# GpSimd's head and mask products at other times, and a quad's weighing moved within TensorE's order, in a two-layer decoder

## The chip, the cores and the metric

One Trainium2 chip, all 8 cores. Each of the four batch elements is computed by two cores. Each of the two computes the first layer for all 512 tokens and the second layer for its own half of them, every second token. Nothing passes between cores. The metric is the device time of the slowest core in microseconds, and of several runs the median.

## What is computed

The reference, cut to the parts that the change lies in or beside. x is 4 x 512 x 128; the context is 4 x 32 x 128.

```python
# layer 0: state space mixer, a memory with a strided convolution over x, quantized feed-forward
x = LN(x + mamba(x))
x = LN(x + memory(ctx, x))
x = LN(x + bitlinear(silu(bitlinear(x, w_gate)) * bitlinear(x, w_up), w_down))   # each input quantized per token
# layer 1
x = LN(x + causal_attention(x))             # 16 heads of width 8
Q = x @ wq.T + bq; K = ctx @ wk.T + bk; V = ctx @ wv.T + bv     # cross attention, 32 keys, 16 heads
scores = where(mask == 0, -1e-9, Q K.T / sqrt(8))
x = LN(x + softmax(scores) V @ wo.T + bo)
x = LN(x + shared(x) + sum over top 2 of 8 experts)
```

## The kernel before

Each engine has an order written out by hand, and semaphores tie the orders together. A wait stops everything behind it on its engine. The tokens lie in NT = 4 tiles of 128, handled as two halves of two tiles; a core's own tokens are NU = 2 tiles in layer 1.

**GpSimd's list** (lines 369 to 431). After the mixer it computes the reciprocal roots of the layer norms (`rstd_of`, L386), each on request of DVE. Behind those of the second norm stand two products for the cross attention, which spread a vector over heads and multiply by a head mask: `kblk` (L407, 128 x 512, waits for `kcol_ready`) and `vblk` (L410, 128 x 512, waits for `vrow_ready`). TensorE reads kblk at L1100, behind a wait for all four tiles of the hidden layer, and vblk at L1275, in the cross attention. Then come the two roots of the third norm, and behind them the mask products `mbias` (L417 and L420, four of 128 x 512, two for each own tile), which wait for `mq_sb` and are read by DVE at L846 in the cross attention. Last come the causal masks of the probabilities of quads 0 to 2 (L428), four products for each quad.

**DVE in the feed-forward part** (L762 to L804). For each half: apply the norm (L644), largest magnitude (L767), scale (L768, two columns), reciprocal (L769), quantize (L771 for each tile, L773), factors for the gate (`gsc`, L774 and L775, two columns each, written with a step of two). Then, for each half, gate times up (L783, waits for `g_act`, which ScalarE raises by one for each of the four Silu tiles `gact`), its maximum (L787), quantize again (L789 to L794). After the down projection it makes the third norm: L799, statistics, and x3 by L644, two tiles for each half. `x_ready[2]` counts these tiles. TensorE transposes each x3 tile as it comes (L1122) and projects keys and queries (L1113).

**The attention.** The 16 heads are 4 quads; a head of a quad sits in a group of 32 rows of TensorE. `PLACES` lists 36 fillings of three PSUM banks in turn: for each quad eight score tiles (4 heads x 2 own tiles, `fill`, L1139), from which DVE takes the row maxima (L815, `drained`), and one place in which the maxima are transposed (L1143 two filler products, then a wait for the quad's last drain, then L1146) and added to the queries (L820). With these TensorE forms the scores again, turned (L1152): `turned_later(g)` for three key tiles, `turned_first(g, pair)` for the first one, each waiting for `exp_done` of the four banks it overwrites. ScalarE exponentiates them (L436, tiles `decay_mem` and `hid_mem`), GpSimd masks them, and `weigh(g)` (L1185, 32 products) multiplies with the values and waits for `live_pool`. The three-bank ring makes each `fill(p)` wait until place p - 3 is drained. Loop L1207 interleaves quad g's scores with the turned scores of quad g - 1 and the weighing of quad g - 2. `warm` products (L913, L1143, L1222) compute nothing that is used.

Of the kernel before, what the change touches and what calls it, by code (L numbers as in the profile page):

```python
# [16 lines left out]
P = 128  # L17
NT = T // P
# [71 lines left out]
def decoder(nc, a, shapes, out):  # L90
    with ExitStack() as ctx:
# [60 lines left out]
        warm = sb("warm", [P, T], BF16)  # L152
# [132 lines left out]
        x_ready = [sem(f"x{k}_ready") for k in range(1, 7)]  # L285
# [7 lines left out]
        g_act = sem("g_act")  # L293
# [11 lines left out]
        filled, drained = sem("filled"), sem("drained")  # L305
# [29 lines left out]
        def place_bank(p):  # L335
            return bank[p % 3]
# [31 lines left out]
        @block.gpsimd  # L368
        def _(pool):
            pool.memset(warm[:], 1.0).then_inc(warm_ready, 1)  # L370
            pool.memset(minus_half[:], -0.5).then_inc(pool_set, 1)
            pool.memset(magic[:, 0:1], MAGIC).then_inc(pool_set, 1)
            pool.memset(magic[:, 1:2], -MAGIC).then_inc(pool_set, 1)
            pool.memset(gpad[:], 0.0).then_inc(pool_set, 1)
            pool.memset(vpad[:], 0.0).then_inc(pool_set, 1)
            pool.wait_ge(pool_set, 5)

            for s in range(2):
                for hg in range(2):
                    pool.memset(vpad[:, :, 8 * hg + 4 * s:8 * hg + 4 * s + 4, 16 + s:17 + s], 1.0).then_inc(pool_set, 1)  # L380
            pool.memset(far[:], 0.0).then_inc(pool_set, 1)
            pool.memset(smax[:], 0.0).then_inc(smax_set, 1)

            def rstd_of(k, half, tt):
                pool.wait_ge(var_ready[k - 1], half + 1)
                pool.tensor_tensor(rstd[:, k - 1, tt], var[:, k - 1, tt], minus_half[:, tt],  # L386
                                   ALU.pow).then_inc(rstd_ready[k - 1], 1)


            pool.wait_ge(b_ready, 1)  # L390
            for t in range(NT):
                pool.wait_ge(dec_ready, t + 1)
                pool.tensor_tensor(bt[:, t], dec[:, t], bs[:, None, t * P:(t + 1) * P].broadcast_to([P, 4, P]),  # L393
                                   ALU.mult).then_inc(bt_ready, 1)
            pool.wait_ge(z_act, 2)
            for t in range(NT):
                if t == NT - 1:
                    rstd_of(1, 0, slice(0, 2))
                pool.wait_ge(ya_ready, t + 1)
                pool.tensor_tensor(ya[:, :, t * P:(t + 1) * P], ya[:, :, t * P:(t + 1) * P],  # L400
                                   zs[:, :, t * P:(t + 1) * P], ALU.mult).then_inc(yg_ready, 1)
            rstd_of(1, 1, slice(2, 4))
            for half in range(2):
                rstd_of(2, half, slice(2 * half, 2 * half + 2))

            pool.wait_ge(kcol_ready, 1)
            pool.tensor_tensor(kblk[:], kcol[:, None].broadcast_to([P, H, CTX]),  # L407
                               hmask[:, :, None].broadcast_to([P, H, CTX]), ALU.mult).then_inc(kv_blk, 1)
            pool.wait_ge(vrow_ready, 1)
            pool.tensor_tensor(vblk[:], vrow[:, None].broadcast_to([P, 4, D]), vmask[:], ALU.mult).then_inc(kv_blk, 1)  # L410
            for half in range(2):
                rstd_of(3, half, slice(2 * half, 2 * half + 2))

            pool.wait_ge(vrow_ready, 1)
            pool.wait_ge(mq_sb, 2)
            for u in range(NU):
                pool.tensor_tensor(mbias[:, u], bias_scores[:].rearrange("p (h k) -> p h k", k=CTX),  # L417
                                   mkeep[:, None, u].broadcast_to([P, H, CTX]), ALU.mult).then_inc(mbias_ready, 1)
                pool.wait_ge(mbias_ready, 2 * u + 1)
                pool.tensor_tensor(mbias[:, u], mbias[:, u], mfill[:, None, u].broadcast_to([P, H, CTX]),  # L420
                                   ALU.add).then_inc(mbias_ready, 1)
            arrived(pool, "pack_sel")
            live = live_as(live_bits.bitcast(I32))
            for g in range(POOL_QUADS):
                for i, diagonal in enumerate(diagonals(g)):
                    pool.wait_ge(exp_done, 4 * g + i + 1)
                    bits = diagonal.bitcast(I32)
                    pool.tensor_tensor(bits, bits, live[i], ALU.mult).then_inc(live_pool, 1)  # L428
            for k in (4, 5, 6):
                for u in range(NU):  # L430
                    rstd_of(k, u, slice(u, u + 1))
# [474 lines left out]
        def _(pe):  # L906
# [225 lines left out]
            def fill(p):  # L1132
                kind, g, u, i = PLACES[p]
                dst = place_bank(p)
                if p >= 3:
                    pe.wait_ge(drained, p - 2)
                if kind == "s":
                    keys = (u + 1) * Q
                    mmul(dst[:, 0:keys], q1[group(i, GROUP), g // 2, g % 2, u * P:(u + 1) * P],  # L1139
                         kT[group(i, GROUP), g // 2, 0:keys], start=True, stop=True).then_inc(filled, 1)  # L1140
                else:
                    for _ in range(2):
                        mmul(dst, warm[:, 0:P], warm[:], start=True, stop=True)  # L1143
                    pe.wait_ge(drained, LAST_SCORES[g] + 1)
                    for u in range(NU):
                        last = turn(dst[:, u * P:(u + 1) * P], smax[:, g, u], ident[:])  # L1146
                    last.then_inc(filled, 1)
# [19 lines left out]
            def turned_first(g, pair):  # L1167
                pe.wait_ge(exp_done, 4 * g + pair + 1)
                for i in (2 * pair, 2 * pair + 1):
                    last = turned(g, i, 0)  # L1170
                last.then_inc(st_ps, 1)
# [35 lines left out]
            for g in range(1, QUADS):  # L1207
                first = 9 * g - 1
                if g == 2:
                    pe.wait_ge(k_sb, 3)  # L1210
                    pe.wait_ge(q_sb, 3)
                for p in range(first, first + 5):
                    fill(p)
                turned_later(g - 1)
                fill(first + 5)
                fill(first + 6)
                turned_first(g - 1, 0)
                fill(first + 7)
                turned_first(g - 1, 1)
                pe.wait_ge(drained, first + 6)  # L1220
                for _ in range(2):
                    mmul(place_bank(first + 8), warm[:, 0:P], warm[:], start=True, stop=True)  # L1222
                fill(first + 8)
                if g >= 2:
                    weigh(g - 2)
            fill(len(PLACES) - 1)
            turned_later(3)
            turned_first(3, 0)
# [236 lines left out]
```

## Time and profile before

| | us |
|---|---|
| runs | 181.83, 183.45, 192.69 (median 183.45) |
| the profiled execution | 182.41 |
| its slowest core's span (core 1) | 180.6 |
| spans of the eight cores | 177.0 to 180.6 |
| PE busy in that span | 151.0 |
| DVE busy | 89.6 |
| ScalarE busy | 68.1 |
| GpSimd busy | 36.1 |

The span is from a core's first to its last instruction; the execution's own time holds 1.8 us more around it. Busy times of the engines overlap. The spans tell nothing of which engine's work the end hangs on; for that the chain and the timeline are read.

### The profile page before, as it was taken

The page shows a single profiled execution, that of the slowest core. Times are in us where ns is not written, and L with a number is a line of the kernel's source. Part 1 is how long each engine was busy: PE and PEld are TensorE (multiplying, and loading weights), DVE is VectorE, ACT ScalarE, POOL GpSimd, SP SyncE. Part 2 cuts the span into 40 slices and gives each one's busy share as a digit, 9 for nine tenths or more (in the row PEclk, how much of TensorE's full clock was granted, in tenths as well). Part 3 has the DMA queues.
Part 4 walks back from the last instruction along what each step waited for, and adds up shares of the span by engine and source line. Part 5 has one row for each costly group of instructions (what it writes and reads, how often), then busy time and mean ns, then how long its engine had stood idle before and what let it go on. Part 6 is the DMA issues. An engine that isn't in the chain of part 4 may idle for free.

```text
span 180.6 us, 3020 instructions; the slowest of 8 cores (177.0 to 180.6 us)
## 1 busy us (share of the span) xinstructions
PE 151.0 (84%) x1174; PEld 96.9 (54%) x1174; DVE 89.6 (50%) x280; ACT 68.1 (38%) x130; POOL 36.1 (20%) x54
## 2 busy tenths in 40 slices
PE   0578987999996767768998999789887899999990
PEld 0225543768772323335452454455356489999990
DVE  0082457754449986843466746231596443121224
ACT  2069394740000454603243506151126149323220
POOL 8100074014307000490005415000200200000002
PEclk9999996699999999978999999988999999999997
DMA  5999999400000000000000000000000000000001
GB/s 132 234 302 311 323 347 330 189 4 4 0 0 0 0 0 0 4 0 0 0 2 5 0 0 4 0 4 0 0 0 0 0 4 2 0 0 4 0 0 29
DMA packets 2656, 10.08 MB, mean 56 GB/s; under 512 B 433, under 2 KB 1105, under 8 KB 2258
## 3 DMA queue, kind: packets, MB, share of 16 engines
q1 hardware_dynamic: 2498, 9.62, 17.1%
q10 hardware_dynamic: 144, 0.26, 0.5%
q8 instruction: 9, 0.15, 0.4%
q14 instruction: 5, 0.04, 0.1%
HBM read 9.75 MB, written 0.13 MB: 55 GB/s over the span
## 4 chain that ended last, share of the span: by engine, by line
PE 64%; DVE 14%; DMA 7%; ACT 6%; issue 3%; POOL 2%; SPq 1%; POOLq 0%; DVEq 0%; ACTq 0%
PE bank L1318 9%; PE bank L1300 9%; DMA s_pack_out<-in_pack_out 7%; PE bank L1139 7%; PE bank L913 4%; PE bank L1152 4%; PE bank L1185 3%; PE bank L1113 3%; ACT decay_mem L436 3%; DVE x L644 3%; POOL rstd L386 2%; PE bank L988 2%; DVE hid_mem L783 2%; PE bank L991 1%; ACT hq_mem L436 1%
## 5 line engine op out<-in xcount | busy, mean ns | idle before, releaser
L815 DVE CUSTOM_DVE_ANT_0 level_mem<-bank,s_pack_sel 128x256 bf16<-128x256 f32 (+1 forms) x32 | 16.7, 556 | 17.0 <-PE bank L1139 16.9
L386 POOL TENSOR_TENSOR rstd<-var,minus_half 128x2 f32<-128x2 f32 (+1 forms) x12 | 7.5, 624 | 85.9 <-DVE var L638 85.7
L913 PE MATMUL bank<-warm 128*128 128x512 bf16 x84 | 21.9, 394 | 1.2 <-DVE bsuf L732 1.2
L436 ACT ACTIVATE level_mem<-bank 128x512 f32<-128x512 f32 (+2 forms) x30 | 12.7, 436 | 22.8 <-PE bank L1300 16.9
L1318 PEld LDWEIGHTS bank<-experts,level_mem 128*128 128x128 f32 x144 | 18.6, 191 | 1.1 <-ACT level_mem L436 0.2
L1318 PE MATMUL bank<-experts,level_mem 128*128 128x128 f32 x144 | 18.9, 276 | 0.0
L1300 PE MATMUL bank<-x5T,experts 128*128 128x256 f32 x72 | 18.5, 382 | 0.0
L1139 PE MATMUL bank<-chan_mem 32*128 32x256 f32 (+1 forms) x64 | 17.5, 528 | 0.6 <-DVE smax L815 0.6
L436 ACT ACTIVATE decay_mem<-bank 128x896 f32<-128x896 f32 (+1 forms) x12 | 9.2, 820 | 15.0 <-PE bank L1152 13.4
L896 DVE SCALAR_TENSOR_TENSOR hq_mem<-bank,gates,hq_mem 128x128 f32<-128x128 f32 x16 | 5.6, 350 | 18.7 <-PE bank L1318 18.7
L1300 PEld LDWEIGHTS bank<-x5T,experts 128*128 128x128 f32 x72 | 12.4, 191 | 1.5 <-ACT x5T L436 0.5
L913 PEld LDWEIGHTS bank<-warm 128*128 128x128 bf16 x84 | 8.1, 101 | 8.4 <-DVE bsuf L732 1.3
L1152 PE MATMUL bank<-conv_mem,chan_mem 32*128 32x192 f32 (+3 forms) x128 | 9.8, 324 | 2.2 <-ACT decay_mem L436 1.3
L918 PE MATMUL bank<-xT,w_in 128*128 128x512 f32 x8 | 5.9, 902 | 6.6 <-DMA w_in<-in_w_in 6.6
L428 POOL TENSOR_TENSOR decay_mem<-decay_mem,s_pack_sel 128x384 int32<-128x384 int32 x6 | 5.9, 1004 | 23.3 <-ACT decay_mem L436 23.3
L1152 PEld LDWEIGHTS bank<-conv_mem,chan_mem 32*128 32x128 f32 x128 | 6.0, 184 | 7.5 <-ACT decay_mem L436 6.2
L393 POOL TENSOR_TENSOR decay_mem<-decay_mem,token_mem 128x512 f32<-128x512 f32 x4 | 5.5, 1404 | 18.5 <-ACT decay_mem L436 18.5
L661 DVE SCALAR_TENSOR_TENSOR conv_mem<-bank,s_pack_conv,conv_mem 128x511 f32<-128x511 f32 (+2 forms) x6 | 4.4, 747 | 9.7 <-ACT conv_mem L436 9.6
L1139 PEld LDWEIGHTS bank<-chan_mem 32*128 32x128 f32 x64 | 5.7, 183 | 4.2 <-DVE smax L815 3.1
L918 PEld LDWEIGHTS bank<-xT,w_in 128*128 128x128 f32 x8 | 2.3, 297 | 9.3 <-issue 9.3
L633 DVE BATCH_NORM_STATS2 stats<-bank 128x6 f32<-128x128 f32 x12 | 3.2, 292 | 5.8 <-PE bank L1053 1.9
L400 POOL TENSOR_TENSOR level_mem<-level_mem,chan_mem 128x256 f32<-128x256 f32 x4 | 2.9, 724 | 13.6 <-DVE level_mem L723 13.6
(239 smaller groups left out, 271.8 us busy)
## 6 DMA issues: line engine op xcount, KB each, us to landing
experts<-in_w SPq DMA_DIRECT2D x3, 1536.0 KB, 22.8
s_pack_ffn<-in_pack_ffn SPq DMA_DIRECT2D x1, 768.0 KB, 9.9
s_pack_cross<-in_pack_cross SPq DMA_DIRECT2D x1, 748.0 KB, 14.7
s_pack_lev<-in_pack_lev SPq DMA_DIRECT2D x1, 576.0 KB, 12.1
s_pack_mem<-in_pack_mem SPq DMA_DIRECT2D x1, 560.0 KB, 13.7
s_pack_att<-in_pack_att SPq DMA_DIRECT2D x1, 512.5 KB, 16.3
s_pack_out<-in_pack_out SPq DMA_DIRECT2D x1, 448.0 KB, 13.1
s_pack_bc<-in_pack_bc SPq DMA_DIRECT2D x1, 320.0 KB, 7.6
```

The costliest lines, as they stand in the source:

```text
L386: pool.tensor_tensor(rstd[:, k - 1, tt], var[:, k - 1, tt], minus_half[:, tt], ALU.pow).then_inc(rstd_ready[k - 1], 1)
L393: pool.tensor_tensor(bt[:, t], dec[:, t], bs[:, None, t * P:(t + 1) * P].broadcast_to([P, 4, P]), ALU.mult).then_inc(bt_ready, 1)
L428: pool.tensor_tensor(bits, bits, live[i], ALU.mult).then_inc(live_pool, 1)
L436: return nc.scalar.activation(out_, in_, func, **kw)
L815: V.tensor_tensor_reduce(out=masked_scores[:, p % 4, 0:keys], in0=place_bank(p)[:, 0:keys], in1=tri_q[:, T - keys:], scale=1.0, scalar=NEG ...
L896: V.scalar_tensor_tensor(out=moe[:, e % 2, u], in0=source, scalar=gates[:, u, e - 1:e], in1=moe[:, (e - 1) % 2, u], op0=ALU.mult, op1=ALU. ...
L913: mmul(bank[free][:], warm[:, 0:P], warm[:], start=True, stop=True)
L918: mmul(bank[c][:], w_in[:, c * P:(c + 1) * P], xT[:], start=True, stop=True).then_inc(xz_ready, 1)
L1139: mmul(dst[:, 0:keys], q1[group(i, GROUP), g // 2, g % 2, u * P:(u + 1) * P], kT[group(i, GROUP), g // 2, 0:keys], start=True, stop=True). ...
L1152: return mmul(bank[4 + i][:, lo:lo + w], kT[group(i, GROUP), g // 2, t * P:(t + 1) * P], q2[group(i, GROUP), g, t * OWN:Q], start=True, st ...
L1300: last = mmul(dst[:, c * Q:(c + 1) * Q], experts[:, e, lo:lo + P], x5T[:], start=True, stop=True)
L1318: last = mmul(bank[2 + 2 * (e % 2) + u][:, 0:P], act_h[:, e % 2, c, u * P:(u + 1) * P], experts[:, e, FF + c * P:FF + (c + 1) * P], start= ...
```

## The change

Three waits on GpSimd: kblk also waits for the first of the four Silu tiles (`g_act` 1), vblk for the third (`g_act` 3), and the mbias products for all four x3 tiles in place of `vrow_ready` (which had been met long before). In TensorE's loop over quads 1 to 3 the weighing of quad g - 2 and the two filler products go from their places around the last score to the place between the scores `first + 6` and the first turned scores of key tile 0. The fillers are written to the bank of the place `first + 7` in place of `first + 8`. No instruction that computes is added or taken away, and no DMA is touched.

```diff
             pool.wait_ge(kcol_ready, 1)
+            pool.wait_ge(g_act, 1)
             pool.tensor_tensor(kblk[:], kcol[:, None].broadcast_to([P, H, CTX]),
                                hmask[:, :, None].broadcast_to([P, H, CTX]), ALU.mult).then_inc(kv_blk, 1)
             pool.wait_ge(vrow_ready, 1)
+            pool.wait_ge(g_act, 3)
             pool.tensor_tensor(vblk[:], vrow[:, None].broadcast_to([P, 4, D]), vmask[:], ALU.mult).then_inc(kv_blk, 1)
             for half in range(2):
                 rstd_of(3, half, slice(2 * half, 2 * half + 2))
 
-            pool.wait_ge(vrow_ready, 1)
+            pool.wait_ge(x_ready[2], NT)
             pool.wait_ge(mq_sb, 2)
...
                 turned_later(g - 1)
                 fill(first + 5)
                 fill(first + 6)
+                if g >= 2:
+                    weigh(g - 2)
+                pe.wait_ge(drained, first + 5)
+                for _ in range(2):
+                    mmul(place_bank(first + 7), warm[:, 0:P], warm[:], start=True, stop=True)
                 turned_first(g - 1, 0)
                 fill(first + 7)
                 turned_first(g - 1, 1)
-                pe.wait_ge(drained, first + 6)
-                for _ in range(2):
-                    mmul(place_bank(first + 8), warm[:, 0:P], warm[:], start=True, stop=True)
                 fill(first + 8)
-                if g >= 2:
-                    weigh(g - 2)
```

## Rows read from the trace of the kernel before

**Rows 1.** List of cores: time from first to last instruction, mean granted clock

```profile
core 1: 180.6 us, clock 0.956
...
core 5: 179.5 us, clock 0.970
```

**Rows 2.** Page, the chain that ended last, by engine

```profile
PE 64%; DVE 14%; DMA 7%; ACT 6%; issue 3%; POOL 2%; SPq 1%; POOLq 0%; DVEq 0%; ACTq 0%
```

**Rows 3.** Timeline, core 1 (start, us, engine, line, operation, count), quantizing the input

```profile
55.88 1.05 POOL L407 TENSOR_TENSOR kblk<-kcol,s_pack_cross 128x512 f32<-128x512 f32 x1
56.26 0.69 DVE L768 TENSOR_SCALAR amax<-amax 128x2 f32<-128x2 f32 x1
56.88 1.26 POOL L410 TENSOR_TENSOR vblk<-vrow,s_pack_cross 128x512 f32<-128x512 f32 x1
...
57.18 1.24 DVE L771 TENSOR_SCALAR xqf<-x,ainv 128x128 f32<-128x128 f32 x2
...
60.14 0.17 DVE L768 TENSOR_SCALAR amax<-amax 128x2 f32<-128x2 f32 x1
...
60.54 0.48 DVE L771 TENSOR_SCALAR xqf<-x,ainv 128x128 f32<-128x128 f32 x2
```

**Rows 4.** Timeline, core 1, the first Silu tile and the DVE steps after it

```profile
60.35 0.69 ACT L436 ACTIVATE gact<-bank,gsc 128x512 f32<-128x512 f32 x1 [0.76 <-PE bank L1075]
...
61.06 0.29 DVE L773 TENSOR_SCALAR xq<-xqf 128x256 bf16<-128x256 f32 x1
61.27 0.22 DVE L774 TENSOR_SCALAR gsc<-amax,wscale 128x2 f32<-128x2 f32 x1
```

**Rows 5.** Timeline, core 1, third norm: GpSimd and the x3 tiles

```profile
74.01 0.69 POOL L386 TENSOR_TENSOR rstd<-var,minus_half 128x2 f32<-128x2 f32 x1 [15.87 <-DVE var L638]
...
75.36 0.60 DVE L644 TENSOR_SCALAR x<-xqf,mv,rstd 128x128 f32<-128x128 f32 x2
...
76.21 1.26 POOL L417 TENSOR_TENSOR level_mem<-wtmp,mkeep 128x512 f32<-128x512 f32 x1
76.28 2.62 DVE L644 TENSOR_SCALAR x<-xqf,mv,rstd 128x128 f32<-128x128 f32 x2 [0.33 <-POOL rstd L386]
...
77.55 1.26 POOL L420 TENSOR_TENSOR level_mem<-level_mem,mfill 128x512 f32<-128x512 f32 x1
```

**Rows 6.** One stretch, core 1, then 5 (third from last: granted clock); their first drains

```profile
79.50:82.50 3.00, 3.00 (x11) 2.37 (x10) 0.00 (x0) 0.96 (x3) 1.80 (x2) 0.50 0.00 0
...
79.50:82.50 3.00, 3.00 (x22) 2.28 (x20) 0.00 (x0) 2.04 (x5) 2.16 (x2) 1.00 0.00 0
...
84.14 0.42 DVE L815 CUSTOM_DVE_ANT_0 level_mem<-bank,s_pack_sel 128x256 bf16<-128x256 f32 x1 [5.24 <-PE bank L1139]
...
82.82 0.42 DVE L815 CUSTOM_DVE_ANT_0 level_mem<-bank,s_pack_sel 128x256 bf16<-128x256 f32 x1 [3.57 <-PE bank L1139]
```

**Rows 7.** Chain of core 1 in order of time (start, us, what), quads 1 and 2

```profile
96.68 1.11 PE bank L1139 x5
...
98.53 0.60 PE bank L1143 x2
...
101.90 0.48 PE bank L1152 x2
...
103.46 0.54 PE bank L1222 x2
104.00 1.05 PE bank L1139 x2
105.05 1.22 PE bank L1185 x32
106.28 0.63 PE bank L1139 x4
```

**Rows 8.** Timeline, core 1: scores before the turned ones, GpSimd's mask, a drain beside it

```profile
100.68 1.08 PE L1139 MATMUL bank<-chan_mem 32*128 32x512 f32 x4
...
94.67 1.97 POOL L428 TENSOR_TENSOR decay_mem<-decay_mem,s_pack_sel 128x384 int32<-128x384 int32 x2 [13.29 <-ACT decay_mem L436]
...
95.09 0.69 DVE L815 CUSTOM_DVE_ANT_0 level_mem<-bank,s_pack_sel 128x512 bf16<-128x512 f32 x1
```

## The prediction

> **What bounds the kernel.** I read the list of cores first, then the chain that ended last, then the timeline of the slowest core around each edited line, and at last the granted clock by stretches. The list of cores [rows 1] is there to see that the time is the slowest of eight cores doing the same work: core 1 ends at 180.6 us and core 5 at 179.5, and the profiled execution's own time of 182.41 is 1.8 above core 1's span. The chain [rows 2] says that nothing but order and dependence bounds it: it changes engine all the time, PE has 64% of it, DVE 14%, POOL 2%. So an edit counts only where it shortens this chain, and GpSimd's own busy time counts for nothing. What GpSimd does to others can count.
>
> That is what the timeline shows at two places, in the same form on all eight cores. At the first, DVE quantizes the input of the feed-forward part, two halves with the same instructions. In the second half L768 takes 0.17 and the pair L771 0.48. In the first half, while GpSimd runs kblk (55.88 to 56.93) and vblk (56.88 to 58.14), they take 0.69 and 1.24, and each ends just behind the end of the product beside it [rows 3]. At the second place the first pair of L644 takes 0.60, and the next pair takes 2.62 while two mbias products of 1.26 each run [rows 5]. A DVE instruction there waits until the whole GpSimd product is over, and GpSimd's second product, issued at 77.55, came in between the two L644 that stood one behind the other.
>
> **Part 1, kblk and vblk out of the first place.** Saved: 0.69 - 0.17 = 0.52 and 1.24 - 0.48 = 0.76, together 1.28. All of it is on the path: these DVE steps follow each other without a gap up to L783, and what runs beside them (PE's fillers) ends earlier. Where do the products go? kblk now waits for the first Silu of the gate, which runs from 60.35 to 61.04, so it starts near 61.10 in old times (a start counted from the same chain, which all moves up together). There DVE is in L773 (61.06 to 61.35), with L774 (61.27), L775 and L783 behind [rows 4]. L774 is of L768's kind, a tensor_scalar of two columns from SBUF to SBUF. If it is held as L768 was, kblk gets in when L773 leaves at about 61.30 and L774 ends just behind it, at 61.30 + 1.05 = 62.35, in place of 61.49: 0.9 given back, since L775 and L783 stand behind it and the chain to the second gate goes on through L783. GpSimd got between two waiting L644, so it may get between L773 and L774. Ends of this price: 0, if L774 is over before or is not held, and 1.1, all of kblk and its start. I take 0.9, by the nearest row, L768, and keep 0 as a rival because two things differ in L774: its output has a step, and GpSimd has to win against a DVE that is already busy.
>
> The Trainium skill, SBUF — State Buffer, section "Who interferes with whom", says that VectorE and GpSimd share a pair of SBUF ports which the first to issue holds for its whole instruction, that tensor_scalar can use them, and that tensor_reduce or an instruction with one SBUF input outside the two-port modes does not. Its VectorE: DVE Perf Modes, section "What auto-detection actually checks", asks for even outer counts and for no step of one, so by it L774 can be held and the sum would come to 178.9; if the step spared L774, it would come to 178.0. That held instructions end with the product, the trace agrees (56.95 against 56.93); no row shows the case of a step.
>
> vblk now waits for the third Silu, about 66.4, and runs beside L783, which reads a bank and one SBUF tile, and L787, a reduction. Neither form is slowed anywhere I can see: the nearest row is L815, also a bank and one SBUF tile, which takes 0.69 beside GpSimd's mask of 0.98 each [rows 8]. 0, with 1.26 as its far end. Queued behind the two new waits on GpSimd is only the reciprocal root for x3, and GpSimd was idle for 15.87 us ahead of it [rows 5]. The PE that reads kblk waits for the fourth hidden tile too, which needs three later Silus. No DMA and no SP queue is touched.
>
> **Part 2, mbias behind x3.** The pair of 2.62 becomes 0.60: 2.02 saved, and PE's transposes wait for exactly this pair; three fillers issued before them keep PE until about the same time, so I count 2.0. The four products now run for some 5 us while DVE is idle (3.57 to 5.24 of idle ahead of the first L815 [rows 6]) and may overlap the first L815, which by [rows 8] costs 0 (far end 1.26). Behind them on GpSimd is only the mask of quad 0, at 94.67. mbias is read long after attention.
>
> **Part 3, the clock.** Behind the stall TensorE's clock falls on some cores and on others not: core 1 is granted 0.50 (1.2 GHz) from 79.5 to 82.5, core 5 keeps 1.00 (2.4 GHz), both after PE had waited for L644. The first L815 therefore comes after 5.24 us of idle on core 1 and after 3.57 on core 5 [rows 6]: 1.67 is the price of that fall. With the 2 us hole gone PE has hardly a gap there. I take it that core 1 wins its 1.67 back (ends 0 and 1.67).
>
> **Part 4, the weighing.** In quad 2 the scores before the turned ones end at 101.76, and the turned scores start at 101.90 behind the exponential [rows 7, 8]. That wait is 0.14 long, while the weighing takes 1.22 [rows 7]. So it cannot be hidden there, and its old place hid something: in quad 1, with no weighing, PE finishes three scores side by side in 1.11 (96.68 to 97.79) and then waits 0.74 for the drain of the last. Old order from 101.76: up to the fillers at 103.46, then 0.54, last score 1.05, weighing 1.22, next two scores 0.63, end 106.91. New order: weighing 1.22, fillers 0.54, turned scores and a score 1.56 (103.46 - 101.90), last score with the next two beside it 1.11, wait 0.74: 5.17, end 106.93. Difference 0. In quad 3 there are no next scores, and the maxima's filler of 0.54 lies in the wait: old 0.14 + 1.56 + 0.54 + 1.05 + 1.22 + 0.54 = 5.05, new 1.22 + 0.54 + 1.56 + 1.05 + 0.74 = 5.11. In quad 1 the two fillers now begin in the 0.14: -0.14. Sum -0.06, taken as 0. Ends: -2.4, both weighings hidden whole, and +1.5, the wait of 0.74 added in two quads.
>
> **The sum.** On any core: -1.28 + 0.9 - 2.0 + 0 = -2.4. Core 5, which has no fall to win back, goes to 179.5 - 2.4 = 177.1. Core 1 goes to 180.6 - 2.4 - 1.67 = 176.5. Core 5 is then the slowest, and with 1.8 around the span the run takes 178.9. That is 3.5 under the profiled execution and 4.55 under the median of 183.45, which I take as the same kernel with an ordinary scatter of about 0.8 on each side (181.83 was the lowest).
>
> **Rivals.**
> - L774 is not held (its step, or kblk waits until DVE's small steps are over). For it: DVE is there first. Against it: the two L644. Part 1 then brings its whole 1.28: 178.0.
> - The clock still falls near x3 on a late core. For it: core 1 fell. Against it: the hole is gone, and core 5 kept 2.4 GHz even with it. Core 1 then ends at 178.2, a run of 180.0; core 5 with a fall of its own at 178.8, a run of 180.6.
> - The weighing costs: the bare waits are added and nothing overlaps, +1.5, 180.4.
> - The weighing is hidden whole after all, as if PE stood idle for the exponentials: -2.4, 176.5. The 0.14 speaks against it.
> - Slower than before: PE's bare waits at the ends of quads, added to the wait for L820, let the clock fall on the slowest core inside the score stage. For it: the stage is where PE's time is the chain's time, so a fall is paid in full. Against it: the new order adds only 0.74 of bare wait to a quad. By core 1's price three falls are 3 x 1.67 = 5.0, a run of 178.9 + 5.0 = 183.9. It decides from 3.5 us, a little over two falls, and is over 2% slower only from about 4.3 falls on.
> - That the change does not do what it says: the mbias products could hold L815 as they held L644. +1.3, inside the range.
>
> **How the numbers follow.** Forecast 0.45, own range 178.2 to 179.7; L774 not held 0.25; clock still falling 0.16; weighing costs, or L815 held, 0.06; weighing hidden 0.04; slower 0.04. A measurement of this kernel can tell about 2% from no change, 3.7 us: faster means under about 179.7 against the median, or under 178.8 against the profiled time. Of the forecast three quarters lie under such a line (0.32 with its scatter), of the second case nearly all (0.24), of the hidden weighing all 0.04, of the others nothing: 0.60 faster, 0.36 the same, 0.04 slower. The range takes in L774 free with the scatter below, and the falls of the clock above: 176.8 to 181.0; outside it are the hidden weighing and the slower case.
>
> **What would show it.** Right: L768 at 0.17 and L771 at 0.48 in both halves; both L644 pairs at 0.60; L774 near 1.0, beginning while kblk runs; fillers, then turned scores, with L1185 ending at about the old place less the shift; no clock under 1.00 between x3 and the first scores on core 1. Wrong: L774 at 0.22; a PE wait at the exponentials well over 0.14; L815 over 0.69; L783 longer beside vblk; a score stage that is shorter or longer by more than 0.5.

## The result, and the profile after

| | before | after |
|---|---|---|
| runs, us | 181.65, 181.83, 183.45, 192.69 | 176.20, 177.12, 177.43, 182.18 |
| median, us | 182.64 | 177.28 |
| the profiled execution, us | 182.41 | 176.20 |
| its slowest core's span, us | 180.6 (core 1) | 174.4 (core 0) |

The ratio leaves out the runs of 182.18, in which one die was granted a lower clock, and of 192.69, far above the others. One more run of the kernel after took 176.89. The ratio is 0.9704, 95% interval 0.9625 to 0.9782: 3.0% faster. The forecast of 178.9 stood against the profiled execution, which came at 176.20, 2.7 below it. The range was 176.8 to 181.0: the median of 177.28 lies in it, the profiled execution 0.6 below.

Each core's span is cut at events that all versions have. The cores repeat one another within 0.02 us, except where TensorE's clock falls. "Fall" below means that: a granted clock of 0.50 (1.2 GHz) for some us in place of 1.00 (2.4 GHz).

| stretch, us | before | after |
|---|---|---|
| statistics of the 2nd norm to the first gate-times-up (L783, now L785) | 7.37 | 6.89 |
| on to the first drain (L815, now L817) | 20.94 on three cores, 22.6 to 23.6 on five with a fall | 18.92 on all |
| on to the first L820 (now L822) | 7.92 | 7.92 |
| three quads, from each L820 to the next | 7.32 + 8.31 + 7.74 = 23.37 (two cores 24.8, fall) | 6.54 + 7.48 + 7.08 = 21.10 on all |
| last L820 to the softmax denominators (`rden`) | 7.37 on three, 8.8 to 9.0 on five with a fall | 9.0 on five, 10.0 to 10.1 on three, all with a fall |
| on to the end | 56.4 | 56.4 |

From the second norm to the end the mean of the eight cores went from 125.81 to 120.60, 5.2 less: 0.48 from GpSimd's first place, 2.02 from x3, 1.18 from the falls near x3 that are gone, 2.63 from the quads (2.27, and the two falls there), less 1.09 given back by falls in the last stretch.

Four views of the kernel after follow. The list of cores, slowest and fastest:

```profile
core 0: 174.4 us, clock 0.961
...
core 7: 171.7 us, clock 0.979
```

The page of the profile: granted clock in 40 slices of core 0's span (tenths; 9 is 90% or more), and the chain by engine.

```profile
PEclk9999997599999999999999999659999999999999
...
PE 66%; DVE 14%; DMA 7%; ACT 4%; issue 4%; SPq 2%; POOL 1%; POOLq 0%; DVEq 0%; ACTq 0%
```

The chain is of the kind of before [rows 2]; GpSimd's share fell from 2% to 1%, ScalarE's from 6% to 4%. The clock dips in the 7th and 8th slice, and in the 26th and 27th (109 to 118 us); near x3, at 74 to 80 us, nothing dips.

The timeline of core 0, DVE and GpSimd (start, us, engine, line, operation, count; in brackets the idle time before it and what ended it):

```profile
55.34 0.17 DVE L770 TENSOR_SCALAR amax<-amax 128x2 f32<-128x2 f32 x1
...
55.74 0.48 DVE L773 TENSOR_SCALAR xqf<-x,ainv 128x128 f32<-128x128 f32 x2
...
58.98 1.07 POOL L408 TENSOR_TENSOR kblk<-kcol,s_pack_cross 128x512 f32<-128x512 f32 x1 [3.99 <-ACT gact L438]
...
59.07 1.01 DVE L776 TENSOR_SCALAR gsc<-amax,wscale 128x2 f32<-128x2 f32 x1
...
65.06 1.41 DVE L785 SCALAR_TENSOR_TENSOR hid_mem<-bank,gsc,gact 128x512 f32<-128x512 f32 x2 [0.58 <-ACT gact L438]
65.11 1.27 POOL L412 TENSOR_TENSOR vblk<-vrow,s_pack_cross 128x512 f32<-128x512 f32 x1 [5.05 <-ACT gact L438]
...
74.87 0.60 DVE L646 TENSOR_SCALAR x<-xqf,mv,rstd 128x128 f32<-128x128 f32 x2 [0.33 <-POOL rstd L386]
...
79.04 0.42 DVE L817 CUSTOM_DVE_ANT_0 level_mem<-bank,s_pack_sel 128x256 bf16<-128x256 f32 x1 [3.56 <-PE bank L1141]
...
79.47 1.27 POOL L422 TENSOR_TENSOR level_mem<-level_mem,mfill 128x512 f32<-128x512 f32 x1
...
79.73 0.42 DVE L817 CUSTOM_DVE_ANT_0 level_mem<-bank,s_pack_sel 128x256 bf16<-128x256 f32 x1
```

Read against [rows 3, 4, 5]: the two steps that took 0.69 and 1.24 beside kblk and vblk are at 0.17 and 0.48. kblk now holds the step L776 (L774 of before): 1.01 in place of 0.22, ended with kblk at 60.05 to 60.08. The x3 pair is at 0.60 in place of 2.62. Gate times up beside vblk (1.41) and the drain beside a mask product (0.42) are not slowed.

The chain of core 0 in order of time, quad 2 (start, us, what):

```profile
95.87 1.22 PE bank L1187 x32
97.09 0.54 PE bank L1223 x2
97.63 0.41 PE bank L1154 x2
98.05 0.02 PE bank L1141
98.07 0.22 PE bank L1154 x3
98.28 0.43 PE bank L1141 x2
...
99.49 0.69 PE bank L1141 x2
100.18 0.54 PE bank L1145 x2
```

Here is the surprise. From the end of the ordinary scores (95.87) to the next filler (100.18) it takes 4.31; in the kernel before the same way took 5.15 (101.76 to 106.91 [rows 7]). Weighing and fillers cost what they cost before, 1.22 and 0.54. Behind them the chain spends 1.08 in turned scores (L1154) and scores (L1141), 97.63 to 98.71, then waits 0.78 for the row maxima of one place, and spends 0.69 on the place that needed its bank. Before, it was 1.56 for the turned block with one place of scores, and 1.05 for the last place alone [rows 7]. The turned block itself is hardly shorter, as the timeline of the same core shows:

```profile
98.75 0.37 PE L1154 MATMUL bank<-conv_mem,chan_mem 32*128 32x256 f32 x1
```

Its last product ends at 99.12, 1.50 behind 97.63. But three places of scores now run beside it in place of one, and DVE begins with the first of them before it is over.

The granted clock (third from last) of core 0 around the tail's fall: length, then busy time of PE, PEld, DVE, ACT, POOL:

```profile
106.77:110.18 3.41, 1.83 (x28) 1.06 (x26) 1.17 (x5) 1.29 (x3) 0.61 (x2) 1.00 0.00 0
110.18:112.66 2.48, 2.04 (x12) 1.08 (x16) 1.25 (x3) 1.80 (x3) 0.00 (x0) 0.50 0.00 0
112.66:117.12 4.46, 4.46 (x65) 2.63 (x66) 0.45 (x2) 0.60 (x1) 0.00 (x0) 0.51 0.01 4
```

TensorE had been busy 1.83 of 3.41 us, waiting in turn for the last maxima, for L822 and for an exponential, when it went to 1.2 GHz. The last 64 weighing products then ran at that level.

### The profile page after: what moved, and what is told of

Read it like the earlier page. It is cut to its first block, busy times and chain, and to the rows that moved or that the text cites. A ratio compares the mean times of both kernels' runs of the same rounds, so it can differ in the third digit from the quotient of the medians.

```text
span 174.4 us, 3022 instructions; the slowest of 8 cores (171.7 to 174.4 us)
## 1 busy us (share of the span) xinstructions
PE 148.9 (85%) x1174; PEld 96.6 (55%) x1174; DVE 86.8 (50%) x280; ACT 68.0 (39%) x130; POOL 36.6 (21%) x54
## 4 chain that ended last, share of the span: by engine, by line
PE 66%; DVE 14%; DMA 7%; ACT 4%; issue 4%; SPq 2%; POOL 1%; POOLq 0%; DVEq 0%; ACTq 0%
PE bank L1320 9%; PE bank L1302 9%; DMA s_pack_out<-in_pack_out 7%; PE bank L1141 7%; PE bank L1154 4%; PE bank L915 4%; PE bank L1187 4%; PE bank L1115 3%; PE bank L990 2%; DVE x L646 2%; DVE hid_mem L785 2%; DVE stats L635 1%; PE bank L993 1%; ACT hq_mem L438 1%; SPq L356 1%
## 5 line engine op out<-in xcount | busy, mean ns | idle before, releaser
L817 DVE CUSTOM_DVE_ANT_0 level_mem<-bank,s_pack_sel 128x256 bf16<-128x256 f32 (+1 forms) x32 | 16.5, 555 | 13.7 <-PE bank L1141 13.6
L915 PE MATMUL bank<-warm 128*128 128x512 bf16 x84 | 21.2, 385 | 1.2 <-DVE bsuf L734 1.2
L1141 PE MATMUL bank<-chan_mem 32*128 32x256 f32 (+1 forms) x64 | 16.3, 521 | 1.0 <-DVE smax L817 1.0
L438 ACT ACTIVATE decay_mem<-bank 128x896 f32<-128x896 f32 (+1 forms) x12 | 9.2, 820 | 11.6 <-PE bank L1154 10.1
L1154 PE MATMUL bank<-conv_mem,chan_mem 32*128 32x192 f32 (+3 forms) x128 | 10.2, 342 | 1.6 <-ACT decay_mem L438 1.1
L920 PE MATMUL bank<-xT,w_in 128*128 128x512 f32 x8 | 6.6, 1002 | 5.3 <-DMA w_in<-in_w_in 5.3
L1154 PEld LDWEIGHTS bank<-conv_mem,chan_mem 32*128 32x128 f32 x128 | 6.6, 192 | 4.9 <-ACT decay_mem L438 2.0
L1141 PEld LDWEIGHTS bank<-chan_mem 32*128 32x128 f32 x64 | 6.2, 184 | 4.3 <-DVE smax L817 3.3
L438 ACT ACTIVATE hid_mem<-bank 128x512 f32<-128x512 f32 x8 | 4.8, 598 | 4.9 <-PE bank L1154 4.9
## 6 DMA issues: line engine op xcount, KB each, us to landing
s_pack_lev<-in_pack_lev SPq DMA_DIRECT2D x1, 576.0 KB, 10.1
```

What stands on the lines that cost most here:

```text
L438: return nc.scalar.activation(out_, in_, func, **kw)
L817: V.tensor_tensor_reduce(out=masked_scores[:, p % 4, 0:keys], in0=place_bank(p)[:, 0:keys], in1=tri_q[:, T - keys:], scale=1.0, scalar=NEG ...
L915: mmul(bank[free][:], warm[:, 0:P], warm[:], start=True, stop=True)
L920: mmul(bank[c][:], w_in[:, c * P:(c + 1) * P], xT[:], start=True, stop=True).then_inc(xz_ready, 1)
L1154: return mmul(bank[4 + i][:, lo:lo + w], kT[group(i, GROUP), g // 2, t * P:(t + 1) * P], q2[group(i, GROUP), g, t * OWN:Q], start=True, st ...
```

## The experiments

All are ratios to the kernel before on the same chip. Kernels are described as edits of before or of after.

**Which half brings what.** First, the changed GpSimd waits with TensorE's old order:

```diff
 # in the kernel after
-                if g >= 2:
-                    weigh(g - 2)
-                pe.wait_ge(drained, first + 5)
-                for _ in range(2):
-                    mmul(place_bank(first + 7), warm[:, 0:P], warm[:], start=True, stop=True)
...
+                pe.wait_ge(drained, first + 6)
+                for _ in range(2):
+                    mmul(place_bank(first + 8), warm[:, 0:P], warm[:], start=True, stop=True)
                 fill(first + 8)
+                if g >= 2:
+                    weigh(g - 2)
```

> Only the three waits on GpSimd; TensorE's order as before. Theory: the gains ahead of attention are GpSimd's alone. From the second norm's last statistics to the first L783-type product 6.89 us (before 7.37), from the last x3 pair to the first score drain 4.17 (before 6.19, or 7.86 where the clock falls), no fall of the clock there; the three quads as before, 7.33 + 8.31 + 7.74 = 23.38. Time: 2.5 less than before on a core without a fall, 4.2 less on one with: about 179.0. Rival A: the clock came back only because everything lay elsewhere in the run; then some cores show 5.8 from x3 to the first drain. Rival B: part of the attention's gain comes from GpSimd's new times; then the quads fall below 23.38.

Measured: 0.9747 (0.964 to 0.9854), median 177.91 against 181.55. First stretch 6.89, to the first drain 18.91, no fall there on any core; quads 7.32 + 8.31 + 7.74 (one core 24.8 in all, with a fall); last stretch 7.37 on five cores, 9.0 on three. So the waits alone bring 3.6 us: 0.48, 2.02, and the falls near x3.

Second, the kernel before with the new order and the old GpSimd waits (the diff above, the other way round, in the kernel before):

> Only TensorE's new order; GpSimd's waits as before. Theory: the quads take 6.54 + 7.48 + 7.08 = 21.10, 2.3 less than before, and everything ahead is as before (7.37; 7.86 or 6.19 behind x3). Time: 2.3 less than before if the stretch after quad 3 keeps its 7.4 to 9.0 us, about 180.4; if the new order is what makes the clock fall longer there (10.0 on some cores), only 1.3 less, about 181.4. Rival, the prediction's own step: the order changes nothing, quads 23.3, time as before.

Measured: 0.9938 (0.99 to 0.9975), 180.46 against 181.55. Quads 6.54 + 7.48 + 7.08, as in the kernel after: 2.27 less. The x3 stall stands, with a fall behind it on four cores. The last stretch has a fall on all eight cores, four of them at 10.0 to 10.2, a mean of 9.54 against 8.31. 2.27 gained less 1.23 given back is 1.0; the median shows 1.1.

**Weighing or fillers?** Two kernels that each move one of the two. The fillers alone, in the kernel before:

```diff
                 fill(first + 6)
+                pe.wait_ge(drained, first + 5)
+                for _ in range(2):
+                    mmul(place_bank(first + 7), warm[:, 0:P], warm[:], start=True, stop=True)
                 turned_first(g - 1, 0)
                 fill(first + 7)
                 turned_first(g - 1, 1)
-                pe.wait_ge(drained, first + 6)
-                for _ in range(2):
-                    mmul(place_bank(first + 8), warm[:, 0:P], warm[:], start=True, stop=True)
                 fill(first + 8)
```

> Order before, except that the two full-width filler products go from between the turned scores and the last score to ahead of the turned scores; the weighing stays behind the last score. Theory: full-width products kept the last score from running beside the turned ones, and ahead they cover part of the waits for the exponentials. Quad 1 takes 6.54, quad 2 about 7.6, quad 3 about 7.0: 2.2 less than before, nearly all of the gain. Rival, the weighing hides the exponentials: quad 1 6.54 but quads 2 and 3 within 0.1 of before (8.31 and 7.74), 0.8 less in all.

Measured: 0.9866 (0.978 to 0.9951), 179.94. Quads 6.53 + 7.53 + 6.95 = 21.01. The chain of its core 1, quad 2 (L1219 are the fillers, L1185 the weighing):

```profile
98.33 0.54 PE bank L1219 x2
98.86 0.41 PE bank L1152 x2
...
100.14 0.68 PE bank L1139 x2
100.83 1.23 PE bank L1185 x32
102.05 0.63 PE bank L1139 x4
102.68 0.54 PE bank L1143 x2
```

4.35 from the end of the ordinary scores (98.33) to the next filler (102.68), against 5.15 before and 4.31 in the kernel after. The weighing stands at its old place, and the whole gain of the quads is there. The fall near x3 is there on four cores, the one in the last stretch on five.

The weighing alone, in the kernel before:

```diff
                 fill(first + 6)
+                if g >= 2:
+                    weigh(g - 2)
                 turned_first(g - 1, 0)
...
                 fill(first + 8)
-                if g >= 2:
-                    weigh(g - 2)
```

> Order before, except that only the weighing is moved ahead of the turned scores; the fillers stay between the turned scores and the last score. Theory: quad 1 as before 7.33, quads 2 and 3 gain only what the second exponential cost, about 0.45 each: 7.85 and 7.3, 0.9 less in all. Rival, the weighing hides the exponentials and is the whole gain: 7.48 and 7.08, 1.5 less in all. The prediction's step: 8.3 and 7.8, nothing.

Measured: 1.0032 (0.9978 to 1.0087). Quads 7.32 + 8.34 + 7.95 = 23.61, 0.24 more than before. The sizes of the theory and of its rival were both missed; 8.3 and 7.8, set down for the prediction's step, come nearest to 8.34 and 7.95. Its chain, core 1, quad 2:

```profile
98.90 1.22 PE bank L1185 x32
...
101.19 0.43 PE bank L1152 x2
101.62 0.54 PE bank L1224 x2
102.16 1.11 PE bank L1139 x5
...
104.00 0.61 PE bank L1143 x2
```

98.90 to 104.00 is 5.10, and term by term it is the sum that I had made for the kernel after (5.17): 1.22, the turned block of 1.50 (forecast 1.56), 0.54, 1.11, and the wait of 0.74. That sum holds where the fillers stand between turned scores and last scores. It fails where they stand ahead of both. That the weighing had moved, and no exponential was waited for any more, made the turned block only 0.06 shorter.

**What do the fillers cost at either place?** The kernel before with the two fillers left out of loop L1207 (they compute nothing that is used):

```diff
 # in the kernel with the fillers alone moved
-                pe.wait_ge(drained, first + 5)
-                for _ in range(2):
-                    mmul(place_bank(first + 7), warm[:, 0:P], warm[:], start=True, stop=True)
```

> The kernel before, with the two full-width filler products between the turned scores and the last score left out and nothing in their place; the weighing at its old place. Theory: what matters is that no full-width product stands between the turned scores and the last score, so that those run side by side in different row groups; covering the exponentials' wait is worth nothing by itself. Quad 1 takes 6.3 us, quads 2 and 3 about 7.3 and 6.7 (fillers moved ahead: 6.53, 7.53, 6.95; before: 7.32, 8.31, 7.74). Rival: the gain needs the exponentials' wait to be covered; then leaving out saves only the fillers' own 0.54 a quad: 6.8, 7.8, 7.2. The clock may fall more, since TensorE has more gaps; the quads are read on cores without a fall there.

Quads 6.53 + 7.53 + 6.95, to 0.01 those of the moved fillers; both sizes that I had set down were wrong. Its chain, core 1, quad 2:

```profile
95.41 0.48 PE bank L1152 x2
...
96.97 0.80 PE bank L1139 x2
97.77 1.23 PE bank L1185 x32
...
99.62 0.54 PE bank L1143 x2
```

The ordinary scores end at 95.27, so the way is 4.35 again. Between turned and last scores the fillers cost 0.79, 0.78 and 0.79 in the three quads, though two of them last 0.54: the other 0.25 is the last place of scores, 1.05 on the chain behind fillers and 0.80 without them, where it begins beside the turned block. Ahead of the turned scores they are free. 0.14 of their 0.54 is the wait for the first exponential. The other 0.40 is won back behind them: the turned block takes 1.28 on the chain, in place of 1.56 with a wait for the second exponential inside, and the last scores 0.68 in place of 0.80. No ratio is given, since its runs scattered (180.9 to 194.2). One of its cores was granted 0.50 for some 14 us in the attention, and its second quad took 12.03; whether the fillers would have prevented that is not shown.

**kblk one Silu tile later.** In the kernel after:

```diff
-            pool.wait_ge(g_act, 1)
+            pool.wait_ge(g_act, 2)
             pool.tensor_tensor(kblk[:], kcol[:, None].broadcast_to([P, H, CTX]),
```

> The changed kernel, with kblk waiting for the second Silu tile in place of the first, so that it starts about 0.6 later. Theory: it then runs beside a product that reads a bank and beside a reduction, holds nothing, and the two-column tensor_scalar that took 1.01 takes 0.22. From the second norm's statistics to the first product of the hidden tile 6.09 us (changed kernel 6.89), 0.8 less in all, about 176.5. Rival: what held the small instruction is not kblk but DVE's own queue or its step of two; then it stays near 1.0 and the stretch at 6.89. Second rival: kblk now holds the product beside it; the stretch is 6.09 but the way to x3 grows beyond 14.75.

Measured: 0.9675 (0.9644 to 0.9705), 175.57 against 181.3. First stretch 6.09 on every core, 0.80 less than in the kernel after. Timeline, core 0:

```profile
57.82 0.22 DVE L777 TENSOR_SCALAR gsc<-amax,wscale 128x2 f32<-128x2 f32 x1
57.95 1.40 DVE L785 SCALAR_TENSOR_TENSOR hid_mem<-bank,gsc,gact 128x512 f32<-128x512 f32 x2
58.18 1.05 POOL L408 TENSOR_TENSOR kblk<-kcol,s_pack_cross 128x512 f32<-128x512 f32 x1 [4.57 <-ACT gact L438]
```

kblk runs beside a DVE instruction that reads a PSUM bank, and slows nothing. Both sides of the first place are so shown: the 1.28 of Part 1 is there to be had, and 0.80 of it was given back by L776 alone. The total of the run moves less clearly (its interval lies inside that of the kernel after), since the last stretch has a fall on seven cores.

**Is the fall near x3 due to TensorE's emptiness?** The kernel before, stall left as it is, with eight filler products in it:

```diff
             for half in range(2):
                 for k in range(2):
+                    if half == 1:
+                        keep_warm((3, 5)[k], 7)
                     pe.wait_ge(x_ready[2], 2 * half + k + 1)
```

> The kernel before, with eight more filler products on TensorE in the hole that the stalled x3 pair leaves (three ahead of the third tile's transpose, five ahead of the fourth's); DVE is stalled as before. Theory: the fall of the clock behind x3 comes from TensorE having nothing to do in the hole. From the last x3 pair to the first score drain all cores show 6.2 to 6.4 and none 7.7 to 9.0; time about 1.2 less than before, 180.4. Rival: the fall has nothing to do with the hole (position in the run, or the projections' own work): still two or more cores at 7.7 or above, time as before or 0.2 more.

Measured: 0.9992 (0.9965 to 1.002). Its timeline, core 1:

```profile
73.50 2.63 DVE L644 TENSOR_SCALAR x<-xqf,mv,rstd 128x128 f32<-128x128 f32 x2 [0.33 <-POOL rstd L386]
...
75.00 1.24 PE L913 MATMUL bank<-warm 128*128 128x512 bf16 x5
...
79.69 0.42 DVE L815 CUSTOM_DVE_ANT_0 level_mem<-bank,s_pack_sel 128x256 bf16<-128x256 f32 x1 [3.56 <-PE bank L1141]
```

The pair still takes 2.63, but the first drain comes after 3.56 of DVE idle and not 5.24 [rows 6]; 20.94 to the first drain on all eight cores, where before five had more. So the mechanism is right: fillers in the hole save that fall. The time stayed all the same (180.4 had been expected). In the profiled execution the last stretch now had a fall on six cores, five of them at 10.0 to 10.2, a mean of 9.28 against 8.31, which spends most of what was saved. That the one fall brings on the other is not shown: with GpSimd's waits alone the fall near x3 was gone too, and the last stretch had a fall on only three cores, a mean of 7.99.

**Is the tail's fall of the same kind?** The kernel after, with nine more fillers, two at the last maxima, just ahead of the last stretch, and seven in its waits:

```diff
-                    for _ in range(2):
+                    for _ in range(4 if g == QUADS - 1 else 2):
                         mmul(dst, warm[:, 0:P], warm[:], start=True, stop=True)
...
             fill(len(PLACES) - 1)
+            keep_warm(2, 1)
             turned_later(3)
+            keep_warm(4, 1)
             turned_first(3, 0)
+            keep_warm(1, 1)
             turned_first(3, 1)
```

> The changed kernel, with nine more filler products in the waits between the last quad's scores and its weighing (two more behind the last score, two ahead of the last turned scores, four and one at the waits for the exponentials). Theory: the fall of the clock at 109 to 117 on all eight cores is paid for by TensorE's waits there, and with them filled the stretch from the last sum of maxima to the reciprocal of the weights' sums is 7.4 to 7.6 on all cores in place of 9.0 to 10.1: 1.5 to 2.5 less, about 175.2. Rival: the fillers only stand in the way and the clock falls all the same: 9.0 to 10.1 and up to 0.4 more.

Measured: 0.9625 (0.959 to 0.966), 174.83 against 181.3. The last stretch is 7.52 on all eight cores, and the granted clock is 1.00 on every core from 50 to 160 us. The chain in that stretch, first of the kernel after, then of this one, both core 0:

```profile
110.62 2.03 PE bank L1154 x8
112.66 4.47 PE bank L1187 x64
```

```profile
108.93 0.70 PE bank L1154 x4
109.63 0.32 PE bank L915
109.96 0.63 PE bank L1154 x4
110.59 2.36 PE bank L1187 x64
```

The 64 weighing products take 2.36 at 2.4 GHz and 4.47 at 1.2 GHz. That is 2.1 of the 2.5 between 7.52 and the 10.0 of the slowest core.

**Together.** Three kernels, to see whether the parts add. First the kernel after with kblk one tile later and the nine fillers:

```diff
+            pool.wait_ge(g_act, 2)                      # kblk, in place of 1
+                    for _ in range(4 if g == QUADS - 1 else 2):
+            keep_warm(2, 1)                             # ahead of turned_later(3)
+            keep_warm(4, 1)                             # ahead of turned_first(3, 0)
+            keep_warm(1, 1)                             # ahead of turned_first(3, 1)
```

> The changed kernel with kblk behind the second Silu tile and nine more fillers behind the last quad: the two gains found one by one, together. Theory: they add. 6.09, 4.17, quads 6.53 + 7.48 + 7.08, tail 7.52; 0.8 and on average 1.7 under the changed kernel, about 174.2, and 0.3 under the version with the weighing at its old place, whose third quad takes 7.39. Rival: the same time as that one, 174.7, since 0.3 is inside what cores differ by at the start.

The same, but with the weighing at its old place:

```diff
-                if g >= 2:
-                    weigh(g - 2)
                 pe.wait_ge(drained, first + 5)
...
                 fill(first + 8)
+                if g >= 2:
+                    weigh(g - 2)
```

> All that the runs so far point to: GpSimd's waits with kblk behind the second Silu tile, the weighing back at its old place and only the fillers moved, and the nine fillers of the last quad. Theory, if the terms add: 6.09 ahead of the hidden tile, 4.17 behind x3, quads 6.53 + 7.53 + 6.95 = 21.01, tail 7.4 to 7.6: against the changed kernel -0.8, -0.1 and -1.5 to -2.5, about 174.5, and 0.955 to 0.96 of the kernel before. Rival: what the fillers win behind quad 3 is lost as a fall elsewhere, and it stays at 176 to 177.

And this last with only two fillers, not four, at the last maxima, so with the seven added in the last stretch alone:

```diff
-                    for _ in range(4 if g == QUADS - 1 else 2):
+                    for _ in range(2):
```

> As the run before, but the weighing at its old place, and only two fillers at the last quad's maxima (four there cost the third quad 0.44 with this order). Theory: quads 6.53 + 7.53 + 6.95 = 21.01, and a tail of 7.5 if seven fillers are enough to hold the clock: about 174.1. Rival: with two fillers fewer the clock falls again on some cores, tail 9.0 to 10.1, and about 176.

| | ratio (95%) | median, us | first stretch | quads | last stretch |
|---|---|---|---|---|---|
| new order, nine fillers | 0.9613 (0.9554 to 0.9671) | 174.02 | 6.10 | 6.53 + 7.48 + 7.08 | 7.51 |
| old weighing, nine | 0.9601 (0.9547 to 0.9656) | 174.68 | 6.10 | 6.53 + 7.53 + 7.39 | 7.52 |
| old weighing, seven | 0.9587 (0.9529 to 0.9645) | 173.64 | 6.09 | 6.53 + 7.53 + 6.95 | 7.52 |

The granted clock is 1.00 on all cores of the three from 50 to 160 us. With the weighing at its old place the two more fillers at the last maxima cost 0.44 (7.39 against 6.95); with the new order they cost nothing (7.08 with and without them). So a filler is free only as long as its wait is. The last is the best version: 4.1% under the kernel before, against 3.0% for the change. By the stretches it stands 0.09 under the first of the three, which the intervals can't tell apart.

## Why the prediction was right in its verdict and wrong in a term

**Part 1 held to 0.1.** L768 at 0.17 and the L771 pair at 0.48; L774 held for 1.01 (0.9 more had been written, 0.79 came); kblk got in between two DVE instructions, as it had between two L644. Net -0.48 for -0.38. That L774 writes with a step of two spared it nothing, so the rival of a free L774 is out; it comes true only when kblk is moved off it. The rule of the Trainium skill, SBUF — State Buffer, "Who interferes with whom", held in the two parts that ran here: the SBUF tensor_scalar is held to the end of the GpSimd product, and L785, which reads a bank and one SBUF tile, takes 1.41 with vblk beside it and took 1.41 with nothing beside it in the kernel before. For the reduction no run here shows it, as vblk ended at 66.38, just ahead of it. Its VectorE: DVE Perf Modes, section "What auto-detection actually checks", asks for no step of one, by which L774 could be held, and the 1.01 agrees.

**Part 2 held.** 2.02 for 2.0. The mask products did overlap the first drains, at 0.42, the lower end of the price.

**Part 3 held in its kind.** No core has a fall near x3, and where one was, 1.67 (core 4: 2.67) came back. Filling the hole without removing it showed the cause: with the stall unfilled 20 of 40 cores have the fall (five kernels), filled none of 8, and with the stall gone none of 56 (seven kernels). But I had reckoned with this fall alone. The kernel before has a second one near 117 to 123 us, on five cores, and I carried it over unchanged.

**Part 4 is the step that failed.** Forecast -0.06, taken as 0; measured -0.78, -0.83 and -0.66 in the three quads, -2.27, well over the 0.5 that the prediction names as a sign of being wrong. The failed term is "turned scores and a score 1.56, last score with the next two beside it 1.11, wait 0.74", together 3.41. In the kernel after this part of the way is 1.08, a wait of 0.78, and 0.69 for one more place: 2.55. I took the durations 1.56 and 1.11 from the old order and only set them behind one another anew. But the 1.11 began where the fillers let go: with both full-width fillers ahead, the last scores and one place more run inside the turned block, and the chain leaves it after 1.08. The sum for the new order was right for another kernel, the one that moves the weighing alone (5.10 measured for 5.17). That the weighing could not be hidden was right as well: it stands in the chain with all of its 1.22. The rival "weighing hidden whole, -2.4" comes near the measured size by another mechanism, and the kernels with one part each refute it: weighing alone +0.24, fillers alone -2.36.

The Trainium skill, TensorEngine Tiling (Array Packing), section "Key Properties", says that tiles work in parallel but that a change of the tiling mode first drains TensorE. The runs agree as far as they go: a full-width pair between row-group products costs 0.79, of which 0.54 is the pair's own time and 0.25 the overlap that is lost. Fillers of the row groups' own form were not tried at that place, so how much of the 0.25 is a drain and how much mere order is not shown.

**Not foreseen: the last stretch.** It went from a mean of 8.31 to 9.40, on all eight cores. The rival that ended slower looked for falls inside the score stage, where none came; they came behind it. Whether the new place of the weighing causes them is open: with it a fall is there on 30 of 32 cores (four kernels), with the old place on 24 of 40 (five kernels), and the filled hole has six of its eight with the old place. That the fall hangs on TensorE's gaps is shown: with the waits filled, none of the 32 cores of four kernels has it.

**What was luck.** The verdict "faster" rests on Parts 1 to 3, which alone gave 177.91. But the median of the kernel after lies inside the range in part by luck: 2.27 in the quads and 0.36 of falls there were missed, and 1.09 lost in the last stretch, not foreseen either, hid two fifths of that.

**The slowest core.** Core 1 before at 180.6, core 0 after at 174.4: -6.20 = -0.92 (core 0 reached the second norm that much earlier, ahead of any edited code) - 0.49 - 3.69 (2.02, and the fall of 1.67) - 2.28 (quads) + 1.21 (last stretch 8.79 to 10.00) - 0.03. Without the quads, the tail and the early start the sum is 180.6 - 4.18 = 176.4, just my 176.5 for core 1. I had made core 5 the slowest, at 177.1, for having no fall near x3 to win back.

## What to carry to other kernels

A duration between two events on TensorE holds waits and whatever its neighbours let run beside it, so it can't be carried to another order: list what can run beside what, and reckon with lost overlap wherever a full-width product stands between row-group products. Put fillers where TensorE waits anyway, ahead of the row-group products and not between them, and no more of them than the wait takes. And when a stall goes, look at the next place where the clock can fall, and fill that as well before judging the edit: in the kernel with the filled hole, and in the kernel after, the last stretch took about as much more as the falls near x3 had cost, while seven to nine fillers kept it at 2.4 GHz.

## What the runs showed of the hardware

- Two full-width products of 0.54 between row-group products cost 0.79 of a quad; ahead of them, where TensorE has a wait to spend, nothing.
- A GpSimd product issued between two waiting DVE steps holds the second, even one with a step of two in its output: 1.01 in place of 0.22.
- TensorE's clock went to 1.2 GHz though the engine had been busy 1.83 of the 3.41 us ahead, or, in the kernel before, near x3:

```profile
75.85:79.26 3.41, 1.77 (x8) 0.86 (x9) 2.72 (x3) 0.38 (x1) 3.33 (x4) 1.00 0.00 0
```

  1.77 busy of 3.41, in short pieces with waits between, and 0.50 granted from 79.5 on [rows 6]. A fall costs 1.4 to 2.9 us in these stretches (7.37 against 8.76 to 10.23 in the last one).
- With the fall near x3 saved by fillers, the last stretch had falls on more cores and longer ones (six cores, five at 10.0 to 10.2; 0.9992). With GpSimd's waits alone it had fewer (three cores, 9.0), so that the one causes the other is not shown.
- A dip of the clock early in the span, in the 7th and 8th slice of the page, is in the kernel before and after. It was not tried.
